# A selective-scan mixer: 4 of each sequence's 32 input products on GpSimd, their rows of B spread by DMA, and three places for read-out rows

## The diff under test

Of the 32 steps of a sequence, steps 11, 14, 17 and 20 leave out the spreading on TensorE and the product on VectorE. The 16 rows of B are written to DRAM beside those of C; SyncE issues a spread of the step's row into a single SBUF buffer `bs`, GpSimd multiplies it by `dt * x` in place, and the scan reads `bs`. SyncE issues the row in its iteration k = 7 for step 11, and in k = 12, 15 and 18 for steps 14, 17 and 20, after the read-out row of the iteration; GpSimd has the product for step k + 2 ahead of read-out k. The places for read-out rows are three, not four, and waits that counted products count scans instead.

```diff
--- before.py
+++ after.py
@@ -1407,9 +1407,17 @@
     CB, CD, CT = KW, KW + 1, KW + 2
     FIRST, SECOND = (22, 24, 26, 28), (1, 3, 5, 7)
     ROWS = slice(2 * 16, 3 * 16)
-    XT, PA, PB, HS, HC, CS = 3, 3, 2, 3, 3, 4
-
-
+    INPUT_ROWS = slice(8, 8 + 16)
+    XT, PA, PB, HS, HC, CS = 3, 3, 2, 3, 3, 3
+    APART = (11, 14, 17, 20)
+
+
+
+    def apart(s):
+        return s % STEPS in APART
+
+    def apart_no(s):
+        return sum(apart(i) for i in range(s))
 
     with ExitStack() as ctx:
         place = {}
@@ -1422,6 +1430,7 @@
             return ctx.enter_context(nc.semaphore(name))
 
         c_d = nc.dram_tensor("readout_rows", [BATCH, NS, CTX], F32, kind="Internal").ap()
+        b_d = nc.dram_tensor("input_rows", [BATCH, NS, CTX], F32, kind="Internal").ap()
         xt = sb("m_xt", [P, XT, NT, P], F32)
         xh = sb("m_xh", [P, PAD + CTX], F32R)
         xl = sb("m_xl", [P, PAD + CTX], F32R)
@@ -1448,6 +1457,7 @@
         tq = sb("m_tq", [P, CTX], F32)
         pa = sb("m_pa", [P, PA, CTX], F32)
         cs = sb("m_cs", [P, CS, CTX], F32)
+        bs = sb("m_bs", [P, CTX], F32)
         hs = sb("m_hs", [P, HS, CTX], F32)
         hc = sb("m_hc", [P, HC, CTX], F32)
         yz = sb("m_yz", [P, NB, CTX], F32)
@@ -1501,6 +1511,8 @@
 
         b_done = sem("m_b_done")
         px_done = sem("m_px_done")
+        apart_in = sem("m_apart_in")
+        apart_done = sem("m_apart_done")
         a_done = sem("m_a_done")
         scan_done = sem("m_scan_done")
         cs_in = [sem(f"m_cs_in{i}") for i in range(CS)]
@@ -1563,13 +1575,20 @@
             def rows_out(b):
                 sp.wait_ge(row_ok, HALVES * (b + 1))
                 sp.dma_start(c_d[b], crow[ROWS, :]).then_inc(row_out, 16)
+                sp.dma_start(b_d[b], crow[INPUT_ROWS, :]).then_inc(row_out, 16)
 
             def readout(s):
                 b, n = s // STEPS, s % NS
-                sp.wait_ge(row_out, 16 * (b + 1))
+                sp.wait_ge(row_out, 2 * 16 * (b + 1))
                 if s >= CS:
                     sp.wait_ge(hc_done, s - CS + 1)
                 sp.dma_start(cs[:, s % CS, :], c_d[b, n:n + 1, :].to_broadcast([P, CTX])).then_inc(cs_in[s % CS], 16)
+
+            def inputs_row(s):
+                b, n = s // STEPS, s % NS
+                if apart_no(s):
+                    sp.wait_ge(scan_done, max(i for i in range(s) if apart(i)) + 1)
+                sp.dma_start(bs[:, :], b_d[b, n:n + 1, :].to_broadcast([P, CTX])).then_inc(apart_in, 16)
 
             load(0)
             sp.dma_start(idf[:, :], ident).then_inc(id_in, 16)
@@ -1597,6 +1616,8 @@
                         rows_out(b + 1)
                     if STEPS * b + k + CS - 1 < TOTAL:
                         readout(STEPS * b + k + CS - 1)
+                    if k + 4 in (APART[0], *(at + 5 for at in APART[:-1])):
+                        inputs_row(STEPS * b + min(at for at in APART if at > k + 1))
                     if b == BATCH - 1 and k == 4:
                         sp.wait_ge(scan_done, STEPS * b)
                         for i in range(HALVES * 2):
@@ -1636,6 +1657,10 @@
                     pool.wait_ge(round_ok, 3 * (i - 1) + 3)
                     pool.tensor_tensor(dtx[:, at, c, :], dt[:, at, c, :], xc[:, at, c, :], ALU.mult).then_inc(dtx_ok[c], 1)
 
+            def product(s):
+                pool.wait_ge(apart_in, 16 * (apart_no(s) + 1))
+                pool.tensor_tensor(bs[:, :], bs[:, :], dtx[:, (s // STEPS) % 2, (s % STEPS) // NS, :], ALU.mult).then_inc(apart_done, 1)
+
             def read_out(s):
                 pool.wait_ge(scan_done, s + 1)
                 pool.wait_ge(cs_in[s % CS], 16 * (s // CS + 1))
@@ -1652,6 +1677,9 @@
                 pool.tensor_scalar(sl[:, k * CTX:(k + 1) * CTX], sel_raw[:, k, :], 1.0, 1.0, ALU.mult, ALU.mult).then_inc(sel_ok, 1)
             for b in range(BATCH):
                 for k in range(STEPS):
+                    if k + 2 in APART:
+                        pool.wait_ge(dtx_ok[(k + 2) // NS], b + 1)
+                        product(STEPS * b + k + 2)
                     read_out(STEPS * b + k)
                     if b > 0 and k == 9:
                         power(b - 1)
@@ -1697,11 +1725,11 @@
             def projected(b, half):
                 act.wait_ge(dbl_done, HALVES * b + half + 1)
                 if b >= 2:
-                    act.wait_ge(px_done, STEPS * (b - 1))
+                    act.wait_ge(scan_done, STEPS * (b - 1))
                 act.activation(xs[0:DK, b % 2, half_of(half)], pr[0:DK, half_of(half)], ACT.Copy).then_inc(xs_hi, 1)
                 if b:
-                    act.wait_ge(row_out, 16 * b)
-                act.activation(crow[ROWS, half_of(half)], pr[ROWS, half_of(half)], ACT.Copy).then_inc(row_ok, 1)
+                    act.wait_ge(row_out, 2 * 16 * b)
+                act.activation(crow[0:ROWS.stop, half_of(half)], pr[0:ROWS.stop, half_of(half)], ACT.Copy).then_inc(row_ok, 1)
 
             def softplus(b, c, part):
 
@@ -1715,7 +1743,7 @@
                         act.wait_ge(round_first, 1)
                     act.activation(ex[:, :], pr[:, :], ACT.Abs, bias=cv[:, c, CT:CT + 1]).then_inc(soft, 1)
                     if b >= 2:
-                        act.wait_ge(px_done, STEPS * (b - 2) + NS * (c + 1))
+                        act.wait_ge(scan_done, STEPS * (b - 2) + NS * (c + 1))
                     act.activation(dtx[:, at, c, :], pr[:, :], ACT.Relu, bias=cv[:, c, CT:CT + 1]).then_inc(soft, 1)
                 elif part == 1:
                     act.wait_ge(soft, SOFT * i + 1)
@@ -1779,7 +1807,7 @@
                         if k == 13:
                             act.wait_ge(gz_done, HALVES * TOTAL // NS)
                         tf.act_tokens(act, (k - 13) // 6)
-            act.wait_ge(row_out, 16 * BATCH)
+            act.wait_ge(row_out, 2 * 16 * BATCH)
             for i in range(2):
                 for k in range(tf.KC):
                     tf.act_hidden(act, i, k)
@@ -1875,6 +1903,8 @@
                 b, n = s // STEPS, s % NS
                 if s % STEPS == 0:
                     pe.wait_ge(xs_lo, HALVES * (b + 1))
+                if apart(s):
+                    return
                 if s >= PB:
                     pe.wait_ge(scan_done, s - PB + 1)
                 for half in range(HALVES):
@@ -2019,18 +2049,23 @@
 
             def inputs(s):
 
+                if apart(s):
+                    return
                 b, c = s // STEPS, (s % STEPS) // NS
-                dve.wait_ge(b_done, s + 1)
+                dve.wait_ge(b_done, s - apart_no(s) + 1)
                 if s % NS == 0:
                     dve.wait_ge(dtx_ok[c], b + 1)
                 dve.tensor_tensor(pb[:, s % PB, :], pb[:, s % PB, :], dtx[:, b % 2, c, :], ALU.mult).then_inc(px_done, 1)
 
             def scan(s):
-                dve.wait_ge(px_done, s + 1)
+                if apart(s):
+                    dve.wait_ge(apart_done, apart_no(s) + 1)
+                else:
+                    dve.wait_ge(px_done, s - apart_no(s) + 1)
                 dve.wait_ge(a_done, s + 1)
                 if s >= HS:
                     dve.wait_ge(hc_done, s - HS + 1)
-                dve.tensor_tensor_scan(hs[:, s % HS, :], pa[:, s % PA, :], pb[:, s % PB, :], 0.0, ALU.mult, ALU.add).then_inc(scan_done, 1)
+                dve.tensor_tensor_scan(hs[:, s % HS, :], pa[:, s % PA, :], bs[:, :] if apart(s) else pb[:, s % PB, :], 0.0, ALU.mult, ALU.add).then_inc(scan_done, 1)
 
             def softplus(b, c):
```

## The computation

```python
x_dbl = x_conv @ x_proj_w.T                       # per token: 8 dt, 16 B, 16 C
dt = softplus(dt_lr @ dt_proj_w.T + dt_proj_b)    # 256 channels
dA  = exp(einsum('bld,dn->bldn', dt, A))          # 16 states
dBx = einsum('bld,bln->bldn', dt * x_conv, B_ssm)
def step(h, inp):
    a_t, bx_t, c_t = inp
    h = a_t * h + bx_t
    y_t = einsum('bdn,bn->bd', h, c_t)
    return (h, y_t)
y = ys + x_conv * D_param
return y * silu(z) @ out_proj_w.T
```

## Where the time went without the edit

| | |
|---|---|
| median of 3 runs | 2043.42 us (2042.2 to 2047.28) |
| the profiled execution | 2043.29 us, span 2041.5 us |
| read-outs of the mixer | 128, first start 1494.6 us, last start 1980.2 us |
| VectorE busy, 1550 to 1950 us | 97 to 98% |
| GpSimd busy, 1550 to 1950 us | 74 to 81% |
| DMA share, 1550 to 1950 us | 0.39 to 0.46 |
| granted TensorE clock, 1550 to 1950 us | 0.98, 0.96, 0.98, 0.91 |

### One profiled run, no edit

How to read it: one execution, slowest core, us unless ns; L and a number is a source line. 1 busy time by engine, 2 the same in 40 slices (tenths; PEclk the granted TensorE clock), 3 DMA queues, 4 the chain that set the end, 5 groups by cost and what they waited for, 6 DMA issues and landing times. The chain is left out here.

```text
span 2041.5 us, 31785 instructions
## 1 busy us (share of the span) xinstructions
PE 1885.0 (92%) x10738; PEld 1112.7 (55%) x10738; DVE 1365.9 (67%) x1706; ACT 937.6 (46%) x1145; POOL 1279.1 (63%) x830
## 2 busy tenths in 40 slices
PE   7999999999999999999997999999479898888787
PEld 4555555555555555555554788787344453534346
DVE  5656566666666666666564344444389999999998
ACT  3455545545454545454544222332365646455334
POOL 5677777777777776767675222222056877768664
PEclk9999999999999999999999999999779999999899
DMA  2301010101010101010110212110334443344431
GB/s 97 121 32 47 31 46 31 46 31 46 31 46 31 46 31 46 31 46 31 46 63 16 93 57 98 51 51 10 100 115 147 143 156 135 134 142 166 146 103 62
DMA packets 49143, 148.20 MB, mean 73 GB/s; under 512 B 6274, under 2 KB 7042, under 8 KB 47684
## 3 DMA queue, kind: packets, MB, share of 16 engines
q1 hardware_dynamic: 49092, 147.55, 20.8%
HBM read 124.20 MB, written 23.33 MB: 72 GB/s over the span
## 5 line engine op out<-in xcount | busy, mean ns | idle before, releaser
L364 POOL TENSOR_TENSOR a_acc<-a_acc,a_e 128x1024 f32<-128x1024 f32 (+3 forms) x256 | 502.0, 1961 | 89.3 <-ACT a_e L433 77.9
L433 ACT ACTIVATE a_e<-a_bank 128x1024 f32<-128x1024 f32 (+3 forms) x384 | 345.8, 918 | 335.2 <-PE a_bank L556 180.3
L1644 POOL TENSOR_TENSOR m_hc<-m_hs,m_cs 128x1024 f32<-128x1024 f32 x128 | 302.1, 2370 | 155.2 <-DVE m_hs L2033 108.9
L571 PE MATMUL a_bank<-a_e,a_v 128*64 128x512 f32 (+3 forms) x1536 | 334.6, 549 | 0.4 <-ACT a_e L433 0.2
L2033 DVE TENSOR_TENSOR_SCAN m_hs<-m_pa,m_pb 128x1024 f32<-128x1024 f32 x128 | 292.4, 2285 | 8.2 <-issue 2.4
L651 DVE TENSOR_REDUCE a_part<-a_bank 128x2 f32<-128x1024 f32 (+3 forms) x256 | 252.2, 1017 | 55.0 <-PE a_bank L525 54.9
L364 POOL TENSOR_TENSOR a_acc<-a_e 128x1024 f32<-128x1024 f32 x64 | 153.2, 2394 | 208.7 <-ACT a_e L433 208.7
L1893 PE MATMUL m_py<-m_hc,m_idf 128*128 128x512 f32 x512 | 245.7, 604 | 0.0
L1676 ACT ACTIVATE m_pa<-m_dt,m_av 128x1024 f32<-128x1024 f32 x128 | 144.4, 1145 | 145.1 <-DVE m_hs L2033 144.6
L571 PEld LDWEIGHTS a_bank<-a_e,a_v 128*64 128x64 f32 x1536 | 95.8, 136 | 166.6 <-issue 110.3
L833 POOL TENSOR_SCALAR f_ah<-f_act 128x512 fp32r<-128x512 f32 x96 | 68.3, 711 | 160.5 <-ACT f_act L905 138.2
(11 more groups left out here) (213 smaller groups left out, 3310.5 us busy)
## 6 DMA issues: line engine op xcount, KB each, us to landing
m_cs<-readout_rows SPq DMA_DIRECT2D x128, 512.0 KB, 3.7
a_xb<-in_xT SPq DMA_DIRECT2D x32, 512.0 KB, 4.1
attended<-a_ots SPq DMA_DIRECT2D x64, 256.0 KB, 2.0
f_ot<-attended SPq DMA_DIRECT2D x8, 2048.0 KB, 7.8
a_w<-in_wpk SPq DMA_DIRECT2D x32, 257.0 KB, 2.7
a_e<-in_xT SPq DMA_DIRECT2D x4, 512.0 KB, 8.0
f_xt<-in_x_tok SPq DMA_DIRECT2D x8, 256.0 KB, 7.6
f_raw<-in_w_hid SPq DMA_DIRECT2D x2, 1024.0 KB, 8.8
```

What stands on the lines that cost most here:

```text
L364: pool.tensor_tensor(acc[:, c, :, lo:BANK], before[:, :, lo:BANK], e[:, slot, :, lo:BANK], ALU.add).then_inc(add_done, 1)
L433: act.activation(e[:, slot, :, lo:BANK], ps[:, at, :, lo:BANK], ACT.Exp).then_inc(s_free, 1)
L571: m = pe.matmul(po[h * DK:(h + 1) * DK, lo:BANK], v[:, slot, j, h * DK:(h + 1) * DK], e[:, exp_no(0, c, j) % ESLOTS, h, lo:BANK], start=(j ...
L1644: pool.tensor_tensor(hc[:, s % HC, :], hs[:, s % HS, :], cs[:, s % CS, :], ALU.mult).then_inc(hc_done, 1)
```

## Measured

New time over old: 1.0324, so slower.

The kernel became slower: 2112.3 us median (2108.13 to 2114.52, 4 runs) against 2045.35 us, ratio 1.0324 (95% interval 1.0309 to 1.0338), so +67 us. The profiled execution has a span of 2108.8 us.

A forecast was written before the change was run, and what follows sets the result against it. VectorE sets the mixer's pace, but GpSimd's waits for rows of B add 4.6 us per sequence, less 1.2 for product 11: +3.4, +13.6 in four. Forecast 2056 us, range 2040 to 2070.

The forecast's parts named there:

- The direction: Whole kernel: slower, chance 0.75, against 0.13 faster and 0.12 within 0.3%.
- the first mechanism: Products 14, 17, 20 on GpSimd: row of B issued only after read-outs 11, 14, 17; 5.2 us idle each.
- The sum: End of scan 11 to scan 22: 2.4 + 44 - 7.1 + 2.3 + 2 x 3.49 = 48.6 us, against 44 before.
- The gain that the sum counted: VectorE in the mixer: 16 products of 1.21 us taken off, 19.3 us in all.
- The opposite case: Both rows land within 3.7 us of the wait's end; cycles 1.5 us shorter, about 2038 us; chance of faster 0.13.

## Review

### Why the prediction was wrong

The forecast was 2056 us, at most 2070; measured were 2112.3, 67 us slower than before. The direction and the first mechanism held, the size did not. The forecast put the stretch from scan 11 to scan 22 of a sequence at 44 us before and 48.6 after; it took 40.9 to 46.0 and 61.4 to 62.4.

- The main cause of the loss is the one that the forecast named: SyncE issues the row of B for products 14, 17 and 20 only after the read-out that GpSimd finishes right before it wants that row. The trace has GpSimd idle 79.0 us before 12 products, and with the transfers and their wait taken out the kernel took 2056.6 us, 56 us less.
- **The wait was mis-sized.** The forecast took 5.2 us from read-out to usable row; GpSimd's idle time there was 79.0/12 = 6.6 us. Each of these twelve rows was issued 0.37 us behind a read-out row and landed 5.6 to 6.4 us after its issue, while the read-out row before that, issued 2.7 us ahead, was still under way; the four rows for step 11, with one transfer under way ahead of them, took 4.8 to 5.5. That the transfers under way make the difference fits this, but no run isolates it. The longest landing of the profile before was 5.8, and the estimate should have started from it. Twelve times 1.4 us is 17 us.
- **The step that failed outright is the price of the scan and of the read-out.** The sum kept 2.29 us for a scan and 2.37 for a read-out. A scan that reads both inputs from SBUF took 4.41 us beside a GpSimd multiplication, and the following read-out 4.35 us. With only those scans put back on PSUM the kernel took 2077.4 us, 35 us less. The timeline shows the hand-over: the read-out starts at 1550.89 us, the scan at 1550.96; the read-out ends on time, the scan only at 1555.37, that is 2.1 us after the read-out, and the next read-out, started at 1553.19, ends at 1557.5. One runs while the other stands. In the kernel before with nothing changed but that those scans read SBUF, the time rose from 2043.4 to 2058.0 us; there a scan that started 0.58 us ahead of a read-out kept its 2.29 us, and the read-out took 3.89.
- This agrees with the Trainium skill, "SBUF — State Buffer", section "Who interferes with whom": a VectorE instruction with two SBUF inputs takes its second through a read interface that it shares with GpSimd, and whoever comes second waits until the first instruction is done. The measured 4.41 us is 2.3 of waiting and 2.1 of scanning. Before the change the product lay in PSUM and all 128 scans took 2.27 to 2.29 us, whatever GpSimd did.
- The two causes feed each other. Apart they give back 56 and 35 us, together 72.5 (2112.3 to 2039.8): 18 us belong to both. The trace suggests why: because GpSimd waits for the row and VectorE for the product, the product's end releases read-out and scan in the same instant, the worst meeting (4.41 us); without the row's wait the same scans took 3.0 us in the mean.
- The forecast's sum can be checked without the scans' part: with the scans back on PSUM the wait was 6.2 us, so the sum gives 13.6 + 12 x 1.0 = 26 us of loss, and 32 were measured; the other 6 are not traced. The 35 us of the scans had no term in it at all.
- The gain that the sum counted, 19.3 us of VectorE, is nearly real: with the products left out on both engines the kernel took 2026.6 us, 17 less than before. But GpSimd's products took 11 to 13 us of it away again, even with nothing to wait for and no scan from SBUF (2039.8 us); about 9 of them are VectorE's normalising from SBUF, which took 7.0 us beside them and 4.0 without them, in three sequences. The forecast said that in busy time the products fit, and had no term for this.
- Three readings in the sum were slightly off. From the first to the last of 128 starts are 127 steps of 3.82 us, not 128 of 3.79. Normalising took 3.3 us, as its eight instructions overlap, and not 8 x 0.485 = 3.9. And the first sequence has no normalising in its steps, so its stretch took 40.9 us before, not 44. Together they are worth a few us of 67.
- That three read-out places cost nothing was right: alone they gave 2045.0 us, ratio 0.9999 (0.9989 to 1.0008).
- The opposite case, both rows landing within 3.7 us and a time of 2038 us, did not come near: the shortest landing of a row of B was 4.8 us.

Not tried: a second place for rows of B, so that they could be issued earlier, and the row of B issued ahead of the read-out row.

### What to carry to other kernels

Before work moves from VectorE to GpSimd, ask where its result will lie: a scan that read PSUM and reads SBUF afterwards can be held up by GpSimd's instructions, and hold them up, so busy shares don't add up. Follow the in-order queue that feeds the new work: if the issue stands behind a wait for the consumer's own last instruction, the whole landing time (of the last transfer in the bunch) is exposed each time. And price a move in three runs: the work left out altogether, the work moved with its data at hand, and the real thing.

### What the runs showed of the hardware

- The blocking hits short instructions too: GpSimd's power over 8 columns took 1.65 us beside a scan from PSUM and 3.64 us when it started 0.2 us behind a scan from SBUF.
- VectorE's subtract-and-multiply with one SBUF tensor input, 128 columns, took 0.34 us in the median, but up to 2.41 us when GpSimd ran without a gap beside it. Even in the kernel before, the first of the eight took 1.5 us, until the read-out beside it had ended. The Trainium skill, "SBUF — State Buffer", section "Who interferes with whom", counts `tensor_scalar` among the operations that can enter a mode which takes the ports shared with GpSimd; the 7.02 us for eight of them agree with it, though no run shows which mode they ran in.
- A spread of one row over 128 partitions (512 KB) landed after 3.7 us in the median before the change. After it, a row of B, issued 0.37 us behind such a spread, landed after 5.8 us (4.8 to 6.4), and the spread ahead of it after 4.4 us (3.4 to 5.6).
